# Block-wise 4-bit activation quantisation of a feed-forward stage: GpSimd's steps move to VectorE and ScalarE, with a new order of the stages in a turn

### Which function is being tuned?

```python
GRID = [0.0, 0.5, 1.0, 1.5, 2.0, 3.0, 4.0, 6.0]
MID = [0.25, 0.75, 1.25, 1.75, 2.5, 3.5, 5.0]
def fp4_quant_dequant(x):                       # along the last dim, blocks of 16
    xb = x.reshape(shape[:-1] + (shape[-1] // 16, 16))
    scale = jnp.maximum(jnp.max(jnp.abs(xb), axis=-1, keepdims=True) / 6.0, 1e-12)
    xn = xb / scale
    idx = jnp.searchsorted(MID, jnp.abs(xn))
    return (GRID[idx] * jnp.sign(xn) * scale).reshape(shape)
def fp4_linear(x, w):
    return jnp.einsum('bsk,nk->bsn', fp4_quant_dequant(x), fp4_quant_dequant(w))
def ffn(x, w_gate, w_up, w_down):               # 256 -> 704 -> 256
    h = silu(fp4_linear(x, w_gate)) * fp4_linear(x, w_up)
    return fp4_linear(h, w_down)

x = x + xattn(layernorm(x), ctx, ...)           # layer 0
x = x + ffn(layernorm(x), w_gate, w_up, w_down)
x = x + mlstm(layernorm(x), ctx, ...)           # layer 1
x = x + ternary_ffn(x, w1)
```

### What was edited?

The feed-forward's activation quantisation no longer uses GpSimd (the weights' still does). The multiplications with the block scales go to VectorE. ScalarE makes m in place by a rectified affine, Relu(2^22 m - 1.5 * 2^22), and VectorE's two fused operations add the 1.5 * 2^22 back: xs + (m + STEP), then (m + STEP) - xs, which is the negated grid value; the block scale is kept negated for that. New stages `xstep` and `hstep` are ScalarE's part. The order in a turn and before the first turn is new. The three stages wait on semaphores of their own.

```diff
+STEP = 1.5 * 2 ** 22
 PAIR = (
-    ("gateup0", "p", 1), ("gateup3", "p", 1), ("hscale", "p", 0), ("gateup1", "p", 1), ("xscale", "p", 3),
-    ("hturn", "p", -1), ("hgrid", "p", 0), ("xturn", "p", 2), ("down", "p", -1), ("xgrid", "p", 3),
-    ("gateup2", "p", 1),
+    ("gateup0", "p", 1), ("hscale", "p", 0), ("gateup1", "p", 1), ("gateup2", "p", 1), ("hstep", "p", 0),
+    ("xscale", "p", 3), ("hgrid", "p", 0), ("gateup3", "p", 1), ("xstep", "p", 3), ("hturn", "p", -1),
+    ("xturn", "p", 2), ("xgrid", "p", 3), ("down", "p", -1),
 )
 SECOND = (
-    ("turn0", 3), ("xgrid", 0), ("out0", 3), ("xscale", 1), ("xgrid", 1), ("xturn", 0), ("gateup", (0, 0)),
-    ("xscale", 2), ("gateup", (0, 1)), ("xturn", 1), ("gateup", (0, 2)), ("ln2", 2), ("xgrid", 2),
+    ("turn0", 3), ("xstep", 0), ("xgrid", 0), ("out0", 3), ("xscale", 1), ("xstep", 1), ("xgrid", 1), ("xturn", 0),
+    ("gateup", (0, 0)), ("xscale", 2), ("gateup", (0, 1)), ("xstep", 2), ("xturn", 1), ("gateup", (0, 2)), ("ln2", 2),
+    ("xgrid", 2),
     ("gateup", (0, 3)),
 @@ GpSimd
+            pool.memset(low_step[:, :], -STEP).then_inc(step_const, 1)
-            def scale_out(dst, xs, scale, nb, m=None):
+            def scale_out(dst, xs, scale, nb):
                 pool.wait_ge(q_round, n["quant"] + 1)
-                if m is not None:
-                    n["chain"] += 1
-                    pool.tensor_tensor(xs, xs, m, ALU.subtract).then_inc(pstep, 1)
-                    pool.wait_ge(pstep, n["chain"])
-            def xscale(p): ...
-            def xgrid(p): ...
-            def hscale(p): ...
-            def hgrid(p): ...
 @@ ScalarE
+            def raise_step(m, ready, made, p):
+                act.wait_ge(ready, p + 1)
+                act.activation(m, m, ACT.Relu, bias=low_step[:, 0:1], scale=2.0 ** 22).then_inc(made, 1)
+            def xstep(p):
+                if p == 0:
+                    act.wait_ge(step_const, 1)
+                raise_step(xm2, xm_ready, xr_ready, p)
+            def hstep(p):
+                raise_step(hm, hm_ready, hr_ready, p)
             def decay(bh):
-                    act.wait_ge(q_scaled, scaled_no["hscale", NT // 2 - 2 + i])
+                    act.wait_ge(hm_ready, NT // 2 - 1 + i)
 @@ VectorE
+            def to_grid_units(src, xs, m, nb, negated, recip, amax, ready):
+                step(dve.tensor_reduce(amax, blocks(src), AX.X, ALU.max, apply_absolute_value=True))
+                step(dve.tensor_scalar(negated, amax, -1.0 / 6.0, -1e-12, ALU.mult, ALU.min))
+                step(dve.tensor_scalar(recip, negated, -(1.0 + 2.0 ** -21), None, ALU.mult))
+                step(dve.reciprocal(recip, recip))
+                step(dve.tensor_tensor(blocks(xs), blocks(src), bc(recip, nb, BLK), ALU.mult))
+                dve.tensor_scalar(m.bitcast(I32), xs.bitcast(I32), 0x7F800000, 0x00400000,
+                                  ALU.bitwise_and, ALU.bitwise_or).then_inc(ready, 1)
+            def round_to_grid(xs, m):
+                step(dve.scalar_tensor_tensor(out=xs, in0=m, scalar=STEP, in1=xs, op0=ALU.add, op1=ALU.add))
+                step(dve.scalar_tensor_tensor(out=m, in0=m, scalar=STEP, in1=xs, op0=ALU.add, op1=ALU.subtract))
             def xscale(p):
-                else:
-                    dve.wait_ge(q_out, quant_no["xgrid", p - 1])
...
-                scales(xn2.rearrange("p a b -> p (a b)"), 32, small[:, 2, 0:32], small[:, 3, 0:32], small[:, 7, 0:32])
+                to_grid_units(xn2.rearrange("p a b -> p (a b)"), xs2, xm2, 32, small[:, 2, 0:32], small[:, 3, 0:32],
+                              small[:, 7, 0:32], xm_ready)
             def xgrid(p):
-                dve.wait_ge(q_scaled, scaled_no["xscale", p])
-                step(grid(xs2, xm2))
+                dve.wait_ge(xr_ready, p + 1)
+                round_to_grid(xs2, xm2)
                 if p >= 1:
                     dve.wait_ge(act_full, act_banks["xturn", p - 1])
-                dve.tensor_tensor(xs2, xs2, xm2, ALU.subtract).then_inc(q_round, 1)
+                dve.tensor_tensor(blocks(xq2.rearrange("p a b -> p (a b)")), blocks(xm2), bc(small[:, 2, 0:32], 32, BLK),
+                                  ALU.mult).then_inc(xq_ready, 1)
             def hscale(p):
-                if p >= 1:
-                    dve.wait_ge(q_out, quant_no["hgrid", p - 1])
-                scales(hid[p % 2]..., nb, small[:, 4, 0:nb], small[:, 5, 0:nb], small[:, 6, 0:nb])
+                to_grid_units(hid[p % 2]..., hxs, hm, nb, small[:, 4, 0:nb], small[:, 5, 0:nb],
+                              small[:, 6, 0:nb], hm_ready)
             def hgrid(p):
-                dve.wait_ge(q_scaled, scaled_no["hscale", p])
-                grid(hxs, hm).then_inc(q_round, 1)
+                dve.wait_ge(hr_ready, p + 1)
+                round_to_grid(hxs, hm)
+                if p >= 1:
+                    dve.wait_ge(act_full, act_banks["hturn", p - 1])
+                dve.tensor_tensor(blocks(hq.rearrange("p a b -> p (a b)")), blocks(hm), bc(small[:, 4, 0:nb], nb, BLK),
+                                  ALU.mult).then_inc(hq_ready, 1)
 @@ TensorE
             def xturn(p):
-                pe.wait_ge(q_out, quant_no["xgrid", p])
+                pe.wait_ge(xq_ready, p + 1)
             def hturn(p):
-                pe.wait_ge(q_out, quant_no["hgrid", p])
+                pe.wait_ge(hq_ready, p + 1)
```

More of the change, by code:

```diff
@@ L150, in plan @@
             "wgrid": 3, "xturn": NT // 2, "gateup": NT // 2, "xscale": NT // 2, "xgrid": NT // 2,
-            "hscale": NT // 2, "hturn": NT // 2, "hgrid": NT // 2, "down": NT // 2, "attend": 2 * B, "leave": 2 * B,
+            "xstep": NT // 2, "hstep": NT // 2, "hscale": NT // 2, "hturn": NT // 2, "hgrid": NT // 2, "down": NT // 2, "attend": 2 * B, "leave": 2 * B,
             "lift": 2 * B}
@@ L214, in fused_layers @@
         gbias = sb("gbias", [64, 1])
+        low_step = sb("low_step", [P, 1])
         selneg = sb("selneg", [P, H1, P], BF16)
@@ L318, in fused_layers @@
         dconst = sem("dve_consts")
+        step_const = sem("step_const")
         act_full, act_read = sem("act_full"), sem("act_read")
@@ L336, in fused_layers @@
         q_round, q_out = sem("q_round"), sem("q_out")
+        xm_ready, xr_ready, xq_ready = sem("xm_ready"), sem("xr_ready"), sem("xq_ready")
+        hm_ready, hr_ready, hq_ready = sem("hm_ready"), sem("hr_ready"), sem("hq_ready")
         pstep = sem("pool_chain")
@@ L377, in fused_layers @@
             applied += name in ("ln1a", "ln3a", "spread")
-            scaled_at += (name == "wscale" and i < 3) + (name in ("xscale", "hscale"))
-            quant_at += (name == "wgrid" and i < 3) + (name in ("xgrid", "hgrid"))
+            scaled_at += name == "wscale" and i < 3
+            quant_at += name == "wgrid" and i < 3
             ln_no[name, i], scaled_no[name, i], quant_no[name, i] = applied, scaled_at, quant_at
@@ L596, in wgrid @@
                     scale_out(wnat[:, 0:m], wxs[:, 0:m], small[:, 0, 0:m // BLK], m // BLK)
[L598 to L609, removed]
-                if p >= 1:
-                    pool.wait_ge(act_read, act_banks["hturn", p - 1])
-                scale_out(hq.rearrange("p a b -> p (a b)"), hxs, small[:, 4, 0:nb], nb, m=hm)
             def decay(bh):
@@ L645, in last @@
                 pool.tensor_tensor(xt, xt, qi, ALU.add).then_inc(y_ready, 1)
-            stages = {"ln1s": power, "xbias": xbias, "krows": krows, "split": split, "ln2": power, "wscale": wscale, "wgrid": wgrid, "xscale": xscale,
-                      "xgrid": xgrid, "hscale": hscale, "hgrid": hgrid, "ln3s": power, "decay": decay,
+            stages = {"ln1s": power, "xbias": xbias, "krows": krows, "split": split, "ln2": power, "wscale": wscale, "wgrid": wgrid, "ln3s": power, "decay": decay,
                       "norm": norm, "norm2": norm2, "ln4s": power, "mtops": mtops, "last": last}
@@ L850, in _ @@
             stages = {"xt": xt, "project": project, "masks": masks, "attend": attend, "lift": lift, "turn0": turn0,
-                      "wturn": wturn, "xturn": xturn, "gateup": gateup, "hturn": hturn,
+                      "wturn": wturn, "xturn": xturn, "gateup": gateup, "hturn": hturn, "xstep": xstep, "hstep": hstep,
                       "x3turn": x3turn, "gates": gates, "gatelog": gatelog, "gatecols": gatecols, "decay": decay,
@@ L1084, in ln2, with blocks @@
                 ln_stats(ln_at["ln2", b], xtiles(b))
+            def blocks(ap):
+                return ap.rearrange("p (b k) -> p b k", k=BLK)
+            def to_grid_units(src, xs, m, nb, negated, recip, amax, ready):
[9 more added lines that the diff above has]
+                step(dve.scalar_tensor_tensor(out=m, in0=m, scalar=STEP, in1=xs, op0=ALU.add, op1=ALU.subtract))
             def xscale(p):
@@ L1125, in hscale, with hgrid @@
             def hscale(p):
-                if p >= 1:
-                    dve.wait_ge(q_out, quant_no["hgrid", p - 1])
-                nb = 2 * FF // BLK
```

(15 more changed lines are left out.)

### Where does the old version spend its time?

How to read it: one execution, slowest core, us unless ns; L and a number is a source line. 1 busy time by engine, 2 the same in 40 slices (tenths; PEclk the granted TensorE clock), 3 DMA queues, 4 the chain that set the end, 5 groups by cost and what they waited for, 6 DMA issues and landing times.

```text
span 672.1 us, 6906 instructions
## 1 busy us (share of the span) xinstructions
PE 491.1 (73%) x2175; PEld 301.2 (45%) x2190; DVE 455.5 (68%) x854; ACT 197.7 (29%) x371; POOL 230.1 (34%) x153
## 2 busy tenths in 40 slices
PE   4548586778779778857957988588879678679623
PEld 2323344336435445544644654355445444355422
DVE  4775865867477478899989974532376585766844
ACT  3104251432323442211211226132455243242200
POOL 2571511233031013355525533550044224416130
PEclk9679899968789899979979999788899778788856
DMA  8897267055333000000060000000030300000000
GB/s 306 209 240 172 73 124 163 4 128 132 72 77 74 19 4 1 0 0 1 0 125 1 0 1 1 0 0 0 1 62 1 62 0 32 1 1 31 1 32 31
DMA packets 30741, 36.71 MB, mean 55 GB/s; under 512 B 12040, under 2 KB 25800, under 8 KB 29128
## 3 DMA queue, kind: packets, MB, share of 16 engines
q1 hardware_dynamic: 30688, 36.01, 22.2%
HBM read 27.42 MB, written 8.59 MB: 54 GB/s over the span
## 4 chain that ended last, share of the span: by engine, by line
DVE 31%; PE 25%; issue 4%; ACT 3%; POOL 3%; DMA 1%; DVEq 0%; POOLq 0%; ACTq 0%
PE out_bank L1609 5%; DVE arena L1030 4%; PE dve_bank L1557 3%; PE dve_bank L1346 3%; PE dve_bank L1599 3%; DVE arena L1028 3%; DVE arena L1031 3%; PE act_bank L1575 2%; DVE arena L1192 2%; DVE small L1019 2%; DVE arena L1098 2%; DVE arena L1119 2%; PE dve_bank L1536 1%; PE dve_bank L1618 1%; PE act_bank L1327 1%
## 5 line engine op out<-in xcount | busy, mean ns | idle before, releaser
L961 DVE TENSOR_REDUCE arena<-dve_bank 128x4 f32<-128x512 f32 x64 | 43.0, 690 | 39.3 <-PE dve_bank L1380 39.0
L675 ACT ACTIVATE arena<-act_bank 128x512 f32<-128x512 f32 (+2 forms) x72 | 34.1, 499 | 110.1 <-PE act_bank L1327 56.8
L576 POOL TENSOR_TENSOR arena<-arena,small 128x1408 f32<-128x1408 f32 (+2 forms) x19 | 40.0, 2104 | 76.4 <-DVE small L1023 76.4
L1536 PE MATMUL dve_bank<-wuT,arena 128*128 128x352 f32 x128 | 46.9, 492 | 20.4 <-DVEq L1122 20.4
L1557 PE MATMUL dve_bank<-wdT,arena 128*128 128x256 f32 x192 | 52.5, 422 | 8.6 <-DVEq L1122 7.0
L1599 PE MATMUL dve_bank<-arena 128*128 128x512 f32 (+3 forms) x128 | 44.1, 475 | 16.8 <-DVE arena L1192 15.2
L722 ACT ACTIVATE arena<-act_bank 128x512 f32<-128x512 f32 x64 | 34.9, 597 | 62.2 <-PE act_bank L1389 60.9
L528 POOL TENSOR_TENSOR rstd<-vpe,nhalf 128x4 f32<-128x4 f32 x16 | 17.4, 1088 | 103.1 <-DVE vpe L894 102.8
L585 POOL TENSOR_TENSOR arena<-arena,small 128x1408 f32<-128x1408 f32 (+2 forms) x19 | 37.7, 1983 | 43.8 <-DVE arena L1052 29.9
L1327 PE MATMUL act_bank<-ident,arena 128*128 128x128 f32 x128 | 19.8, 304 | 41.2 <-DVE arena L901 35.5
L1376 PE MATMUL dve_bank<-maskb,identb 128*128 128x512 bf16 x64 | 30.6, 479 | 25.3 <-PEq L1448 16.0
(11 more groups left out here) (192 smaller groups left out, 1051.8 us busy)
## 6 DMA issues: line engine op xcount, KB each, us to landing
k_parts<-arena SPq DMA_DIRECT2D x8, 384.0 KB, 2.6
q_parts<-arena SPq DMA_DIRECT2D x8, 384.0 KB, 3.1
arena<-k_parts SPq DMA_DIRECT2D x24, 128.0 KB, 3.9
arena<-k_parts SPq DMA_DIRECT2D x8, 384.0 KB, 5.4
arena<-q_parts SPq DMA_DIRECT2D x8, 384.0 KB, 7.1
xres<-in_x SPq DMA_DIRECT2D x4, 512.0 KB, 9.1
ctxT<-in_ctxT SPq DMA_DIRECT2D x4, 512.0 KB, 10.5
arena<-q_parts SPq DMA_DIRECT2D x8, 256.0 KB, 7.9
```

Of the source, the lines that this page charges most:

```text
L576: pool.tensor_tensor(blocks(xs), blocks(src), bc(recip, nb, BLK), ALU.mult).then_inc(q_scaled, 1)
L675: act.activation(dst, src, ACT.Copy).then_inc(act_read, 1)
L961: dve.tensor_reduce(mx[:, kt, t, 4 * g:4 * g + 4], bank()[:, :].rearrange("p (h k) -> p h k", h=4), AX.X, ALU.max).then_inc(dve_read, 1)
L1536: mm = pe.matmul(dst[:, 0:FC], xqT[p % 2][:, k, t * P:(t + 1) * P], wT[:, k, c * FC:(c + 1) * FC], start=(k == 0), stop=(k == KD - 1))
```

### How long did it take before?

| | before |
|---|---|
| median of three runs | 680.07 us (671.54 to 680.34) |
| span of the profiled execution, and its own time | 672.1 us, 671.54 us |
| TensorE (PE) busy | 491.1 us, 73% |
| VectorE (DVE) busy | 455.5 us, 68% |
| GpSimd (POOL) busy | 230.1 us, 34% |
| ScalarE (ACT) busy | 197.7 us, 29% |
| chain that ended last: DVE, PE, issue, ACT, POOL | 31%, 25%, 4%, 3%, 3% |

### What did the forecast say?

VectorE was taken to bound a feed-forward turn, with TensorE close behind at 19 us. About 10 us from the turns and 3.5 us from the last block made about 14 us off: likeliest 666 us, range 652 to 679.

### Did it help?

Slower: a run takes 3.1% more time than it did.

The changed kernel took 695.15 us, the median of four runs (694.76 to 695.32); the kernel before took 678.4 us (671.54 to 680.34, four runs). The ratio on record is 1.0313, with a 95% interval from 1.0268 to 1.0359: slower by 3%. The quotient of the two medians is only 1.025, because the four runs of the kernel before scatter by 9 us; in two later sets of 13 runs each its median was 672.51 and 674.62 us, which fits the ratio on record. The profiled execution took 695.2 us, with a span of 693.5 us against 672.1 before, 21.4 us more; the one before was the fastest of its kernel's four.

What follows compares the result with a forecast made beforehand.

Steps and rivals of the forecast that it cites:

- The interference: On VectorE beside GpSimd: without GpSimd, the 2839 ns bit operation falls under 0.5 us, the 1310 ns normalisation under 0.4 us.
- VectorE's sum: VectorE in a middle feed-forward turn: 8.2 us leave, 6.3 us of added passes come, net about 2 us less.
- The turn of 19.5 us: Middle feed-forward turn falls from 21.4 to some 19.5 us, stopped by TensorE's 19; five and a half turns give about 10.
- ScalarE's step costs about what L1030 did: Last turns, chain of the last block: ScalarE's new step costs about the same as the removed 512-column maximum on VectorE.
- The last turns: Chain of the last block: two GpSimd passes become VectorE passes, first multiplication gains 1 us more; 3.5 us gained.
- The two GpSimd passes that the forecast priced: In the last block's chain: passes of 3.16 and 2.60 us become two VectorE passes of 1.63 us.
- The way to the other side: Last hgrid pass on VectorE waits for late hidden transposes, TensorE's clock falls: turn 23 us or more, kernel 695 us.
- the 8% given to slower: Whole kernel: chance 0.08 of slower, beside 0.50 for faster by over 2% and 0.42 for within 2%.

### Why was the prediction wrong?

**The cause.** ScalarE's two new step stages (`xstep` and `hstep`, which raise the rounding step m) were put ahead of the emptying of PSUM banks in its list, and their input comes late from VectorE. TensorE had its transposes and gate-ups ready and waited 49.3 us for ScalarE in the feed-forward, against 1.5 us before. With both stages moved behind the banks, on ScalarE only and with every instruction of TensorE and VectorE in its old place, the kernel took 668.7 us in place of 695.2 us, and the wait fell to 2.4 us. That is the whole loss: against the kernel before, the ratio went from 1.0313 to 0.9934 (interval 0.9894 to 0.9975). The other way round, with the new division of the work in the old order of the stages the kernel took 661.3 us, and 713.3 us when ScalarE's two steps alone were put in front of the banks.

**The interference: right.** The prediction read the slow single-operand operations on VectorE (2839 ns for a bit operation over 512 columns, 1310 ns for a normalisation over 256) as GpSimd's doing and expected under 500 and under 400 ns without it. They measured 427 and 409 ns, the second just above. The Trainium skill, in GPSIMD Engine Reference, section Key points, says that GpSimd "Shares its SBUF interfaces with VectorE", with contention for VectorE's instructions that are in a 2-port perf mode or have two inputs in SBUF. The trace agrees for two inputs: such an operation over 512 columns took 2.96 us beside GpSimd and 0.69 us without it. The bit operation and the normalisation have one, and the trace does not show in which mode they ran.

**VectorE's sum: right.** The forecast took 8.2 us off a turn, put 6.3 us on and so arrived at 2 us less work. VectorE was busy for 19.99 us in a turn before and for 18.0 us in the changed kernel's middle turn, and the passes cost 1.63 and 0.69 us, where 1.63 and 0.7 were assumed. Over the whole kernel, however, its busy time rose by 7 us (455.5 to 462.5), though it fell by 11.2 us in the five full turns (110.7 to 99.4).

**The turn of 19.5 us: wrong for this kernel.** The step that failed is the one that took VectorE's and TensorE's busy times as the bound of a turn ("where TensorE's 19 us stops it") and gave ScalarE's new step no wait there, and only a price in the last turns ("ScalarE's step costs about what L1030 did", L1030 being VectorE's maximum-and-scale of before). The price was near (1.47 us against 1.26). But an engine works through its list in order, so a stage has a place as well as a price: what stands behind it starts no earlier than its input allows (ScalarE emptied a full bank at 386.92 us, only after its step, whose input was ready at 386.26). The list of ScalarE was in the diff and was not walked through. The middle turn took 23.8 us in place of 21.4. With both steps behind the banks it took 19.27 us, a quarter of a microsecond from the forecast, and the five full turns together took 107.2 us, 11.4 less than before, where about 10 were forecast.

**The stretch ahead of the first turn: left out.** The sum had no term for it, and it cost 5.6 us. 4.9 of them lie behind VectorE's first reciprocal of the last attention block; the stretch from there to the first turn took 31.8 us in place of 26.8. There a gate-up waited 5.15 us for the bank of `xturn`, which ScalarE emptied behind `xstep`. With the steps behind the banks the stretch took 27.7 us.

**The last turns: wrong in sign.** Forecast was a gain of 3.5 us from the shorter chain of the last block. From the block maximum of pair 5 (of eight, counted from 0) to the last addition of `down` the kernel took 87.9 us in place of 74.7 us, a loss of 13.2 us. Here the stage in front was the hidden one: in the last turn that has a step TensorE waited 7.09 us behind it. With the steps behind the banks the stretch took 77.9 us, and in the old order of the stages, also with the steps behind, 71.8 us, which is 2.9 us less than before. The two GpSimd passes that the forecast priced, at 428.06 and 431.28 us, belong to pair 6, the last but one. Its chain from block maximum to transposes took 15.7 us before and 12.5 us with the new division in the old order: the forecast's gain is there, under an order that lets it through.

**The way to the other side: right time, wrong mechanism.** The prediction named 695 us for the case in which VectorE's last pass of `hgrid` waits for the hidden transposes. The kernel took 695 us, but that pass had 0.2 us of waiting in six instances. The wait was on TensorE, for ScalarE. One part of the warning came true: TensorE did fall to its lower clock. Its `down` product took 6.9 to 7.7 us in the first four turns, where it took 6.0 us at a clock of 1.00 and 6.0 us with both steps behind the banks; so the 0.9 to 1.7 us that the lower clock cost in each of these turns went away with the waits. With the old division of the work and the new stage order alone the kernel took 669.1 us, ratio 0.9944, so the order that was suspected costs nothing on those two engines. The agreement of the number is chance, and the 8% given to slower was too low for a diff that puts new waiting stages into a third engine's list.

**What stays open.** With the steps behind the banks the new stage order is still 7 us slower than the old one (668.7 against 661.3 us), most of it in the last turns (77.9 against 71.8 us). The trace suggests that it is because the new order puts `down` behind all four gate-ups, so that layer 1's first transposes start at 397.5 us and not at 392.5 us; no run isolated that. The kernel with the old division loses nothing by the same order, so the two interact. By the ratios to the kernel before the difference is 0.8% (0.9934 and 0.9851), which is 5.6 us.

### What carries over to other kernels?

When a step moves to an engine that is mostly idle, its price hardly matters; its place in that engine's list does. Write down what stands behind the moved step, and who waits for it: a PSUM bank that is ready to be emptied should not stand behind an operation whose input is still being made, where another engine waits for that bank. In a trace this looks like an idle engine whose next instruction waits for one engine while a third engine waits for the idle one, and it is mended by reordering that one list, without touching the work.

### What did the runs show of the hardware?

A VectorE operation that starts while GpSimd works can last until GpSimd's instruction has ended, whatever its own length. Four lines of the timeline of the kernel before (two of VectorE, two of GpSimd):

```profile
284.94 3.25 DVE L1030 TENSOR_SCALAR arena<-arena 128x512 f32<-128x512 f32 x1
288.23 2.96 DVE L1031 TENSOR_TENSOR arena<-arena 128x512 f32<-128x512 f32 x1
```

```profile
284.65 3.26 POOL L583 TENSOR_TENSOR arena<-arena 128x1408 f32<-128x1408 f32 x1 [2.49 <-DVE arena L1031]
287.99 2.65 POOL L585 TENSOR_TENSOR arena<-arena,small 128x1408 f32<-128x1408 f32 x1
```

GpSimd's two passes end at 287.91 and 290.64 us, VectorE's at 288.19 and 291.19. The same two VectorE operations took 0.43 and 0.69 us at 259 us, with GpSimd idle. So in these rows the price of the overlap is set by the length of GpSimd's instruction and not by that of VectorE's. The first of the two reads one tensor, the second two. Not every operation pays: VectorE's product with a PSUM bank (L1119) took its usual 0.52 us at 428.73 us, in the middle of a GpSimd pass from 428.06 to 431.21 us.
